# Two-layer transformer on eight cores: first attention with 64-row stacks, value products in groups of eight, gates on GpSimd, and a re-ordered weight quantiser

### What is the reference?

```python
mod = (_silu(L0_c) @ L0_wmod)                       # sa, ca, ga, sb, cb, gb: 128 each
ga, gb = ((2 * (g >= 0) - 1) * max(abs(g), 0.25) for g in (ga, gb))
h = layernorm(x) * (1 + ca) + sa
qkv = h @ W_qkv_v.T @ W_qkv_u.T                     # 16 heads of 8
attn = softmax(q @ k.T / sqrt(8)); y = attn @ v
x = x + ga * (y @ W_o_v.T @ W_o_u.T)
h = layernorm(x) * (1 + cb) + sb
x = x + gb * fp4_linear(silu(fp4_linear(h, w_gate)) * fp4_linear(h, w_up), w_down)
# fp4_linear quantises both operands in blocks of 16; layer 1 takes its own mod, then
# linear attention (features: two softmaxes, cumulative sums, @ Wo) and the experts (top 2 of 8)
```

### Which lines change?

- The query stack of a pair holds both heads (partitions 0 to 63 and 64 to 127), in one array of half the size. The padding zeros and their two memsets go, and ScalarE copies a stack with one instruction instead of two. `s1` and `s2` take 64 partitions of both stacks (`head_rows`).
- `s2` makes, for one head, two key blocks of 256 columns with two products. `pv` runs every fourth step p with eight products (four heads, two key blocks) where it had run every second with four.
- The maxima go into the stacks by four DMAs a round, two for each half.
- `rows0`, `cols1` and `gates1` move from DVE to GpSimd and are written in another form of the same result; the copy of V moves from DVE to ScalarE.
- The second modulation becomes part of `SETUP`; its gates and `gate_wo1` are issued at unit 16.
- Two quantiser steps stand behind the split, three behind the last maxima, and `late` steps come after every step p.

```diff
-    return [(name, 0) for name in names] + [("quant_w", n) for n in range(EARLY_QUANT)] + [("split", 0)]
+    quant = [("quant_w", n) for n in range(FIRST_QUANT)]
+    return [(name, 0) for name in names] + quant[:EARLY_QUANT] + [("split", 0)] + quant[EARLY_QUANT:]
...
-SETUP += [("wout", 0)]
+SETUP += [("wout", 0), ("mod1_cols", 0), ("mod1_rows", 0)]
-LATE = [("weights0", 0), ("weights0", 1), ("mod1_cols", 0), ("weights0", 2), ("gate1_rows", 0)]
+LATE = [("weights0", n) for n in range(3)]
...
-            if p % 2 == 0 and 0 <= p // 2 - 2 < pairs // 2:
-                order.append(("pv", p // 2 - 2))
-            r = (p - 8) // 8
+            if p % 4 == 1 and 0 <= p // 4 - 1 < pairs // 4:
+                order.append(("pv", p // 4 - 1))
+            r = (p - 9) // 8
...
-        if u == 12:
+        if u == 4:
             order.append(("rows0", 0))
-        if u % 8 == 4 and 0 < u // 8 <= QUANT_STEPS - EARLY_QUANT:
-            order.append(("quant_w", EARLY_QUANT + u // 8 - 1))
+        if u == S2_FROM:
+            order += [("cols1", 0), ("gates1", 0), ("gate_wo1", 0)]
...
-    late = [("late", n) for n in range(len(LATE))] + [("gate0", 0), ("cols1", 0)]
+    late = [("quant_w", n) for n in range(FIRST_QUANT, QUANT_STEPS)] + [("late", n) for n in range(len(LATE))] + [("gate0", 0)]
...
+        def head_rows(h):
+            return slice(64 * (h % 2), 64 * (h % 2) + 64)
...
                 for r in range(2):
-                    sp.dma_start(QS[MROW + r:MROW + r + 1, GH * (g % NG):GH * (g % NG) + GH, g // NG * TH:(g // NG + 1) * TH],
-                                 NMT[GH * r:GH * r + GH, g % 2, :]).then_inc(nm_in[g], 16)
+                    for b in range(2):
+                        sp.dma_start(QS[64 * b + MROW + r:64 * b + MROW + r + 1, GH // 2 * (g % NG):GH // 2 * (g % NG + 1), g // NG * TH:(g // NG + 1) * TH],
+                                     NMT[GH * r + GH // 2 * b:GH * r + GH // 2 * (b + 1), g % 2, :]).then_inc(nm_in[g], 16)
...
-                for b in range(2):
-                    step(nc.gpsimd.memset(QS[64 - 64 * b:P - 64 * b, b::2, :], 0.0))
...
+            def gates(g):
+                step(nc.gpsimd.tensor_scalar(gsign[:, :, :], g, 0.0, 2.0, ALU.is_ge, ALU.mult))
+                step(nc.gpsimd.tensor_scalar(gsign[:, :, :], gsign[:, :, :], -1.0, None, ALU.add))
+                step(nc.gpsimd.tensor_tensor(gsize[:, :, :], g, gsign[:, :, :], ALU.mult))
+                step(nc.gpsimd.tensor_scalar(gsize[:, :, :], gsize[:, :, :], 3.0e38, 0.25, ALU.min, ALU.max))
+                return nc.gpsimd.tensor_tensor(g, gsign[:, :, :], gsize[:, :, :], ALU.mult)
...
-                    nc.scalar.copy(QS[0:64, k, :], src[0:64, :])
-                    ins = nc.scalar.copy(QS[64:P, k + 1, :], src[64:P, :])
+                    ins = nc.scalar.copy(QS[:, k // 2, :], src[:, :])
...
-                m = p // 2
-                if m >= 4 and p % 2 == 0:
-                    act.wait_ge(S["pv_done"], m - 3)
+                q, x = p // 4, p % 4
+                if q >= 2 and x == 0:
+                    act.wait_ge(S["pv_done"], q - 1)
...
-                mm(bank[u % 3][:, :], QS[:, h, i * P:(i + 1) * P], KS[:, j, :]).then_inc(S["s1_ps"], 1)
+                mm(bank[u % 3][:, :], QS[head_rows(h), j, i * P:(i + 1) * P], KS[head_rows(h), j, :]).then_inc(S["s1_ps"], 1)
...
-                mm(bank[3 + p % 3][:, :], KS[:, j, c * P:(c + 1) * P], QS[:, 2 * j:2 * j + 2, r // NG * TH:(r // NG + 1) * TH]).then_inc(S["s2_ps"], 1)
+                for at in range(2):
+                    c = 2 * (p // 4 % 2) + at
+                    ins = mm(bank[3 + p % 3][:, at * TH:(at + 1) * TH], KS[rows, h // 2, c * P:(c + 1) * P], QS[rows, h // 2, r // NG * TH:(r // NG + 1) * TH])
+                ins.then_inc(S["s2_ps"], 1)
...
-                pe.wait_ge(S["exp_done"], 2 * m + 2)
-                for x in range(4):
-                    ins = mm(bank[6][32 * x:32 * x + 32, 0:TH], VA[:, c, GH * (r % NG) + x, :], PT[:, m % 4, x, :], c == 0, c == NT - 1)
+                pe.wait_ge(S["exp_done"], 4 * q + 4)
+                for c in (2 * b, 2 * b + 1):
+                    for x in range(4):
+                        ins = mm(bank[6][32 * x:32 * x + 32, 0:TH], VA[:, c, GH * (r % NG) + x, :], PT[:, c, x, :], c == 0, c == NT - 1)
```

More of the change, by code:

```diff
@@ L109, in attention0_order @@
     out0 = [("out0_turn", 0), ("out0", 0), ("out0_add", 0), ("norm_f", 0), ("scale_f", 0)] + [("quant_x", n) for n in range(QUANT_STEPS)]
-    late = [("late", n) for n in range(len(LATE))] + [("gate0", 0), ("cols1", 0)]
+    late = [("quant_w", n) for n in range(FIRST_QUANT, QUANT_STEPS)] + [("late", n) for n in range(len(LATE))] + [("gate0", 0)]
     while done[0] < pairs:
         second(1)
-        if late and done[0] % 2:
+        if late:
             order.append(late.pop(0))
@@ L117, in attention0_order @@
     order += late + out0
-    while done[0] < pairs + 8:
+    while done[0] < pairs + 10:
         second(1)
@@ L471, in power, with rows0_gates, cols1_more, gates1 @@
                 return run
+            def gates(g):
[4 more added lines that the diff above has]
+                return nc.gpsimd.tensor_tensor(g, gsign[:, :, :], gsize[:, :, :], ALU.mult)
+            def rows0_gates(k):
+                pool.wait_ge(S["set_ev"], SETUP.index(("mod0_rows", 0)) + 1)
+                step(gates(rows0[:, 0::GB - GA, :]))
+                step(nc.gpsimd.tensor_scalar(scale_b0, scale_b0, 1.0, None, ALU.add))
+                pool.wait_ge(S["wuT_ready"], 1)
+                nc.gpsimd.tensor_tensor(wou_g[:, :], wuT[:, 3 * C:4 * C], gate_a0[0:R0, :], ALU.mult).then_inc(S["g0_ready"], 1)
+            def cols1_more(k):
+                pool.wait_ge(S["set_ev"], SETUP.index(("mod1_cols", 0)) + 1)
+                nc.gpsimd.tensor_scalar(cols1[:, 1::2], cols1[:, 1::2], 1.0, None, ALU.add).then_inc(S["cols_1"], 1)
+            def gates1(k):
+                pool.wait_ge(S["set_ev"], SETUP.index(("mod1_rows", 0)) + 1)
+                gates(gates_1[:, :, :]).then_inc(S["g1_ready"], 1)
             def gate0(k):
                 pool.wait_ge(S["g0_ready"], 1)
-                pool.wait_ge(S["late_ev"], 1 + LATE.index(("weights0", 2)))
+                pool.wait_ge(S["late_ev"], len(LATE))
                 g = lambda n, k: gate_b0[0:n, :].unsqueeze(1).broadcast_to([n, k, C])
@@ L815, in maxima @@
                 t = slice(half(g // NG)[0], half(g // NG)[-1] + 1)
-                nm = NM[:, t, GH * (g % NG):GH * (g % NG) + GH]
-                step(nc.vector.tensor_copy(NMB[:, g, :, 0], nm))
-                nc.vector.tensor_tensor(NMB[:, g, :, 1], nm, NMB[:, g, :, 0], ALU.subtract).then_inc(S["nm_ready"], 1)
+                nm = NM[:, t, GH * (g % NG):GH * (g % NG) + GH].rearrange("p i (j b) -> p i b j", b=2)
+                high, low = (NMB[:, g, :, r].rearrange("p i (b j) -> p i b j", b=2) for r in range(2))
+                step(nc.vector.tensor_copy(high, nm))
+                nc.vector.tensor_tensor(low, nm, high, ALU.subtract).then_inc(S["nm_ready"], 1)
             def divide0(g):
@@ L875, in scale_f @@
                 scaled("f", xb0, xn[:, 1], half(h))
+                dve.wait_ge(S["g0_ready"], 1)
                 t = slice(half(h)[0], half(h)[-1] + 1)
@@ L1038, in _ @@
             own = dict(
-                stacks_of=stacks_of, norm_q=norm_q, scale_q=scale_q, cols_q=cols_q, rows0=rows0_gates, split=split, s1_max=s1_max,
-                maxima=maxima, v0=v0, divide0=divide0, quant_w=quant_w, late=late, cols1=cols1_more, gates1=gates1, ones1=ones1, out0_add=out0_add, norm_f=norm_f, scale_f=scale_f,
+                stacks_of=stacks_of, norm_q=norm_q, scale_q=scale_q, cols_q=cols_q, split=split, s1_max=s1_max,
+                maxima=maxima, divide0=divide0, quant_w=quant_w, late=late, ones1=ones1, out0_add=out0_add, norm_f=norm_f, scale_f=scale_f,
                 quant_x=quant_x, hidden=hidden, quant_h=quant_h, down_add=down_add, norm_a=norm_a, scale_a=scale_a, f_shift=f_shift, f_sum=f_sum,
@@ L1104, in setup @@
                     ins = mod_rows(dst, 0, GA, 4)
-                else:
+                elif kind == "wout":
                     pe.wait_ge(S["wo0_in"], 16)
@@ L1108, in setup @@
                     ins = mm(dst[:, 0:C], raw_wov, wou_g[:, :])
+                elif kind == "mod1_cols":
+                    pe.wait_ge(S["mod1_in"], 16)
+                    for at, j in enumerate((SA, CA, SB_, CB)):
+                        ins = mod_col(dst[:, at:at + 1], 1, j)
+                else:
+                    mod_rows(dst[:, 0:C], 1, GA, 1)
+                    ins = mod_rows(dst[:, C:2 * C], 1, GB, 1)
                 ins.then_inc(S["set_ps"], 1)
@@ L1122, in late @@
                 kind, k = LATE[n]
-                if kind == "weights0" and k < 2:
+                if k < 2:
                     for q in range(4 * k, min(4 * k + 4, GUB)):
@@ L1185, in s2 @@
             def s2(p):
-                r, c = p // 8, p // 2 % NT
```

(3 more changed lines are left out.)

80 lines of the change are left out of this document (27 added, 53 removed).

### Where does the old version spend its time?

The page is one execution under the profiler, slowest core; times in us unless marked ns, Lnnn a source line. Parts: engine busy times, 40 slices in busy tenths (PEclk is TensorE's granted clock), DMA queues, the critical chain, the costliest instruction groups (busy, mean ns, idle before and its releaser), DMA issues.

```text
span 294.1 us, 4546 instructions; the slowest of 8 cores (290.9 to 294.1 us)
## 1 busy us (share of the span) xinstructions
PE 249.9 (85%) x1616; PEld 175.8 (60%) x1623; DVE 218.5 (74%) x522; ACT 146.1 (50%) x266; POOL 105.3 (36%) x95
## 2 busy tenths in 40 slices
PE   0477989999999859717788999999989999999993
PEld 0233432333343556305467888988988988888993
DVE  7586899999838797899999883877592364548553
ACT  1525988787767631723465455456222243262220
POOL 4970000000002210367998997688581000000000
PEclk9999999999999995985999999999996899999999
DMA  4999600000000000000000000000000000000000
GB/s 109 224 202 290 193 1 2 3 1 3 1 1 3 0 2 0 1 0 1 0 0 3 0 2 0 2 0 2 0 0 2 0 3 1 2 0 0 18 3 18
DMA packets 9702, 8.04 MB, mean 27 GB/s; under 512 B 3472, under 2 KB 8528, under 8 KB 9680
## 3 DMA queue, kind: packets, MB, share of 16 engines
q1 hardware_dynamic: 9680, 7.76, 10.3%
HBM read 7.46 MB, written 0.26 MB: 26 GB/s over the span
## 4 chain that ended last, share of the span: by engine, by line
PE 61%; DVE 23%; POOL 6%; ACT 4%; issue 3%; DMA 1%; SPq 1%; DVEq 0%; POOLq 0%; ACTq 0%
PE bank L1049 53%; DVE xn L754 4%; PE bank L1288 3%; POOL left L505 3%; DVE fsum L922 2%; DVE NM L811 2%; PE bank L1341 1%; POOL left L509 1%; DVE right L721 1%; DVE fmin L915 1%; DMA left<-in_L_attn_W_qkv_v 1%; DVE fmax L916 1%; POOL left L496 1%; PE bank L1212 1%; POOL left L498 1%
## 5 line engine op out<-in xcount | busy, mean ns | idle before, releaser
L1049 PE MATMUL bank<-right 128*32 128x256 f32 (+1 forms) x425 | 62.7, 387 | 3.6 <-DVE NM L811 1.1
L811 DVE TENSOR_REDUCE NM<-bank 128x1 f32<-128x512 f32 x64 | 40.5, 682 | 4.7 <-PE bank L1049 3.7
L1049 PEld LDWEIGHTS bank<-right 128*32 128x32 f32 (+1 forms) x432 | 20.2, 104 | 39.0 <-issue 15.2
L582 ACT ACTIVATE right<-bank 128x512 f32<-128x512 f32 x64 | 37.2, 596 | 11.5 <-PE bank L1049 9.8
L1049 PEld LDWEIGHTS bank<-right,left 128*128 128x128 f32 x320 | 38.6, 197 | 6.0 <-DVE left L929 3.6
L1049 PE MATMUL bank<-right,left 128*128 128x65 f32 x320 | 39.4, 280 | 1.9 <-DVE left L929 1.9
L505 POOL TENSOR_TENSOR left<-left,frec 128x1024 f32<-128x1024 f32 x16 | 30.5, 1908 | 4.4 <-DVE frec L923 4.3
L1049 PE MATMUL bank<-right,w 128*128 128x256 f32 x128 | 30.6, 382 | 0.3 <-DVE right L1016 0.3
L626 ACT ACTIVATE left<-left 128x1024 f32<-128x1024 f32 x16 | 16.9, 1058 | 24.0 <-POOL left L498 24.0
L470 POOL TENSOR_TENSOR rstd_f<-var_f,expo 128x2 f32<-128x2 f32 x2 | 1.4, 710 | 75.3 <-DVE var_f L749 75.3
L1016 DVE TENSOR_TENSOR right<-right,bank 128x256 f32<-128x256 f32 x32 | 13.3, 421 | 18.0 <-ACT right L671 17.9
(11 more groups left out here) (213 smaller groups left out, 428.0 us busy)
## 6 DMA issues: line engine op xcount, KB each, us to landing
w<-in_L_ffn_W SPq DMA_DIRECT2D x2, 1024.0 KB, 13.4
left<-in_L_wmod SPq DMA_DIRECT2D x2, 384.0 KB, 6.5
left<-in_L_attn_Wq SPq DMA_DIRECT2D x1, 512.0 KB, 6.1
left<-in_L_attn_Wk SPq DMA_DIRECT2D x1, 512.0 KB, 7.0
wv<-in_L_attn_Wv SPq DMA_DIRECT2D x1, 512.0 KB, 6.6
wo<-in_L_attn_Wo SPq DMA_DIRECT2D x1, 512.0 KB, 9.3
xin<-in_L_attn_x SPq DMA_DIRECT2D x1, 256.0 KB, 3.1
left<-in_L_attn_Kq SPq DMA_DIRECT2D x2, 128.0 KB, 7.4
```

The lines of the kernel that those rows point to most:

```text
L582: nc.scalar.activation(PT[:, m % 4, 2 * (p % 2):2 * (p % 2) + 2, :].rearrange("p j t -> p (j t)"), bank[3 + p % 3][:, :], ACT.Exp, scale=f ...
L811: nc.vector.tensor_reduce(NM[:, i, h:h + 1], bank[u % 3][:, :], AX.X, ALU.max, negate=True).then_inc(S["s1_red"], 1)
L1049: return nc.tensor.matmul(o, l, r, start=start, stop=stop)
```

### What were the times without the change?

| | us |
|---|---|
| median of 3 runs | 295.56 (295.47 to 295.8) |
| the profiled execution | 295.79 |
| its span on the slowest core (core 6) | 294.1 |
| spans of the eight cores | 290.9 to 294.1 |
| busy in the span: PE, DVE, ACT, POOL | 249.9, 218.5, 146.1, 105.3 |

### What happened to the run time?

New time over old: 0.9653, so faster.

The changed kernel takes 285.55 us (median of 4 runs, 284.52 to 285.57), the kernel before, run beside it, 295.61 us (295.47 to 295.80). The ratio is 0.9653, 95% interval 0.9638 to 0.9668: 10.1 us faster, with 285.0 forecast. (Comparisons leave out executions in which the cores of one die show a lower granted clock than those of the other.)

What follows compares the result with a forecast made beforehand. PE, busy 85% of the span, was taken as the bound, with DVE equally full from 41 to 81 us. Gains 3.0 - 0.3 + 4.1 + 1.9 + 2.0 = 10.7 off 295.79, less 0.23, gave 285.0 us, range 283 to 288.

Steps and rivals of the forecast that it cites:

- Start: Up to DVE's four normalising operations: without two memsets they end near 12.6 instead of 15.67 us, 3.0 us gained.
- Opening: 25.6 to 41 us, PE-bound: overlapping score pairs gain 1.9, second modulation and form changes cost more; net 0.3 us lost.
- the 16 changes of form: Opening: PE switches between scores and stacks 16 times more, at 0.08 to 0.11 us each, 1.3 to 1.8 us.
- Rounds: 41 to 81 us: six rounds fall from 6.73 to 6.05 us each, 4.1 us gained.
- I take nothing: First round: DVE's maxima operations may wait once for GpSimd's Wo product, at most 2 us; costed at zero.
- The steady round: Loop of exponential, value block, score pair and second scores: 2.85 us per half, 5.97 a round, taken as 6.05.
- Behind the last maxima: Last maxima to last division: 15.9 us falls to DVE's 14.0, PE's loops nearly equal at 13.8; 1.9 us gained.
- Feed-forward: Wo product gone, so DVE's two normalising operations take 0.6 instead of 2.62 us; 2.0 us gained.
- rival (b): Feed-forward: PE idles near 1 us instead of 2.9 and keeps its clock; up to 3.4 us, kernel 283; 10 in 100.
- Rival (a): Opening, rounds and tail: 64-row products do not overlap, rounds take 6.5 us, kernel 290.0; 22 in 100.
- Rival (c): Rounds: four row transfers become the bound, rounds up to 8.3 us, kernel 298, slower than before; 4 in 100.
- (d): Whole kernel: no change, if the block of eight value products costs what the rest gives; 2 in 100.

Runs made afterwards that it cites:

- the version with one half: Changed kernel with both score products of a pair taken from the same head, so from the same half of PE's rows: 289.49 us, ratio 0.9793.
- the two versions without that meeting: Changed kernel with the Wo product back in the feed-forward (288.16 us), and with it waiting for the third maxima plus two row transfers a round (285.13 us).
- the version without three DVE steps there: Changed kernel with the last three quantiser steps put back between the reductions of three rounds: 287.67 us, ratio 0.9747.
- the doubled version: Changed kernel with eight row transfers a round instead of four, the added ones writing memory that nothing reads: 303.69 us, ratio 1.0269.

### Why was the prediction right, and where it was not?

- **Start, 3.0 forecast, 3.0 measured.** Shown by the memsets put back.
- **Opening, -0.3 forecast, -0.7 measured.** The parts were right: overlap 1.9 (1.7 by the version with one half), second modulation 1.5 (1.34). They add up to -1 with the 16 changes of form. What failed is the discount to 0.3 for "PE's 0.45 us of idle time": PE is busy 16.24 of 16.40 us, there was no idle time to hide it in. What a change of form costs was not measured by itself; the remainder, 0.7 + 1.7 - 1.34 = 1.1 us over 16, would be 0.07 each, if nothing else is in it. At the price of a whole product (0.38 us), which the prediction also weighed, the opening would have lost 4 us more; it lost 0.7.
- **Rounds, 4.1 forecast, 3.3 measured.** The step that failed is "I take nothing" for the operation of a maxima that meets the product of Wo: it cost 0.85 us (on core 6 by the clock instead), inside the bound "at most 2 us once". On the undisturbed cores of the two versions without that meeting the gain is 4.2 (35.4 instead of 39.56 us). By the Trainium skill, SBUF — State Buffer, Who interferes with whom, whoever issues first holds the shared ports for the whole instruction; the prediction weighed that a maxima step then waits for all that is left of the product, and this is what happened (the cast ends at 45.27, the product at 45.24).
- **The count of the rounds.** That 4.2 is so near to 4.1 is in part chance: "six rounds at 6.73" counted too many. Before, the maxima's transposes of core 6 come 6.42, 6.12, four times 6.73 and 5.87 us apart, so the steady rounds are four and gain 3.0 us; the rest comes from the rounds around them.
- **The steady round, 6.05 taken, 5.97 worked out and measured.** Its loop can be followed in the timeline of core 6: exponentials behind a wait or a copy start at 53.04, 55.91 and 59.01, so half rounds of 2.87 and 3.10 us, where 2.85 and 3.12 were worked out. That it fits to 0.01 us is partly luck. The value block takes 1.00 us instead of 1.07; and in one half PE first waits 0.27 us for ScalarE's copy of the turned maxima (L602), a wait that the prediction doesn't have, so that the block starts 0.14 us behind its exponential instead of 0.05.
- **Behind the last maxima, 1.9 forecast, 1.7 measured.** The size was right, the reading of it only in half: "the two nearly meet", but 14.0 was built from DVE's chain, and the version without three DVE steps there is no faster. The chain of waits runs through PE and ScalarE (13.8 in the prediction), and PE is not idle ahead of the weight transposes, as the prediction had expected: they begin at 79.49, 4.2 us behind the last maxima, directly behind other products.
- **Feed-forward, 2.0 forecast, 2.0 measured**, by 2.62 against 0.60 us, and undone by the Wo product put back.
- **PE's clock: rival (b), given 10 in 100, came true beside the forecast.** The prediction saw the mechanism (PE idle about 1 us, "up to 3.4 us") and put it outside the sum; it gave 2.2 us on core 6. That the forecast was met all the same is partly luck: the 2.2 us make good the 0.4, 0.8 and 0.2 us that three terms were too high, and 1.3 us are lost again on the slowest core, core 7, by its stretch at 0.50 from 88.8 us on. 10.7 - 1.4 + 2.2 - 1.3 = 10.2, against 295.79 - 285.54 = 10.25 of the two profiled executions. (10.7 off the profiled execution's 295.79, less 0.23, gives 284.9; the prediction has 285.0.) Why core 7 falls to 0.50 there and the others do not stays open; cores 6 and 7 show the same waits of PE ahead of it (1.17 and 0.49 us).
- **Rival (a)** is refuted, and its price was near (289.5 where it said 290.0). **Rival (c)** did not come, but was nearer than 4 in 100 suggests: the issues take 2.36 us, the landing 1.59 us from the last issue's start, and by the doubled version about 0.1 us is left. **(d)** is out.

### What carries over to other kernels?

Cost each of DVE's short SBUF operations for a meeting with GpSimd's long ones, wherever a GpSimd step is moved: the same product of Wo cost 2.0 us in one place, 0.85 us in another (1.65 where the cast came earlier), and nothing when a wait put it beside reductions. A wait in front of PE can have a second price, the clock behind it: here 2.0 us of saved waiting gave 0.8 to 2.3 us more. And in an in-order queue with two loops of nearly the same length, measure the slack of every engine (here 0.31 us) before moving work to shorten one: it is the most that can be gained.

### What was new about the hardware?

- A 1 KB transfer between two places of on-chip memory could be used 1.59 us after its issue began, and issues follow each other at 0.60 us on SP's queue. Four took 3.4 us from the first issue to the reader. One instruction that writes both halves does the work of two.
- Cores that run the same program at the same times show half-speed stretches at different places (around 40 us on cores 0, 1, 5 and 6, at 88.8 us on core 7, none there on others), and the price of one depends on what it meets: core 6 loses time to it in the first round, but its cast then hardly meets the Wo product, and it is level with core 2 at 45.38 us. The spread of 279.2 to 283.8 us between the cores in one execution is as large as most of the effects studied here, and much of it arises in a part that no version changed: in the profiled execution of the changed kernel, the time from the end of the last feature sum to the end is 76.1 to 76.2 us on five cores, 74.5 on core 3 and 72.9 on cores 1 and 5, which end first although they had lost 1.0 us more in the first round. So a term is better read on one core, stage by stage, than from the slowest core's time.
